# Attention scores from separately made queries and keys, in 64 by 64 quarters, in place of keys folded through both weights

**Profile.** The page is one execution under the profiler, slowest core; times in us unless marked ns, Lnnn a source line. Parts: engine busy times, 40 slices in busy tenths (PEclk is TensorE's granted clock), DMA queues, the critical chain, the costliest instruction groups (busy, mean ns, idle before and its releaser), DMA issues.

```text
span 1064.0 us, 32438 instructions
## 1 busy us (share of the span) xinstructions
PE 923.9 (87%) x10928; PEld 776.8 (73%) x10928; DVE 727.8 (68%) x2217; ACT 622.8 (59%) x1352; POOL 489.6 (46%) x584
## 2 busy tenths in 40 slices
PE   6899999999999999999999999985578988887910
PEld 5688788888888888888888888864566766766710
DVE  2976788788888888887888888764444444444438
ACT  3686767677676767676867677740243333443335
POOL 2612536436454364354543644344355555555520
PEclk8999999999999999999999999985688778898865
DMA  8000100101101011011010100000322222222149
GB/s 269 28 22 2 38 22 25 34 6 37 30 13 35 8 37 32 8 35 32 13 35 5 40 20 10 17 15 26 104 71 74 69 70 72 73 76 72 62 148 349
DMA packets 55856, 56.69 MB, mean 53 GB/s; under 512 B 7383, under 2 KB 48769, under 8 KB 55809
## 3 DMA queue, kind: packets, MB, share of 16 engines
q1 hardware_dynamic: 46192, 37.01, 11.6%
q0 software_dynamic: 8704, 17.97, 4.6%
q10 hardware_dynamic: 913, 1.15, 0.3%
HBM read 32.76 MB, written 23.36 MB: 53 GB/s over the span
## 4 chain that ended last, share of the span: by engine, by line
PE 69%; DVE 10%; issue 6%; another core or an unknown queue 4%; ACT 4%; DMA 3%; POOL 2%; ACTq 1%; SPq 1%; DVEq 1%; POOLq 0%
PE bank L856 11%; PE bank L860 9%; PE bank L857 9%; PE bank L983 8%; PE bank L972 7%; PE bank L1000 7%; PE bank L1138 6%; PE bank L955 4%; PE bank L1118 2%; DVE mx L1244 2%; PE bank L1141 2%; PE bank L928 2%; DVE pr L1246 2%; DMA vf<-mixed 1%
## 5 line engine op out<-in xcount | busy, mean ns | idle before, releaser
L856 PE MATMUL bank<-cTh,Ah 128*128 128x256 f32 x584 | 188.8, 323 | 18.3 <-ACT pr L812 8.4
L645 POOL DMA_INDIRECT mixed<-kf,ix_i x144 | 139.4, 968 | 131.0 <-DVE ix_i L1507 91.3
L735 ACT ACTIVATE pr<-pr 128x512 f32<-128x512 f32 x128 | 80.9, 632 | 195.1 <-DVE pr L1246 192.7
L678 ACT ACTIVATE kf<-bank 128x512 f32<-128x512 f32 x256 | 154.6, 606 | 5.3 <-PE bank L860 4.3
L860 PE MATMUL bank<-cTh,Al 128*128 128x256 f32 x512 | 145.6, 284 | 0.0
L857 PE MATMUL bank<-cTl,Ah 128*128 128x256 f32 x512 | 145.5, 284 | 0.0
L552 POOL DMA_INDIRECT slots<-zrow,slot_ix x120 | 121.8, 1015 | 35.2 <-issue 24.0
L1256 DVE TENSOR_TENSOR pr<-pr,ri 128x512 f32<-128x512 f32 x128 | 131.1, 1024 | 4.4
L983 PEld LDWEIGHTS bank<-wo_s,oT 128*128 128x128 f32 x1024 | 127.3, 196 | 8.6 <-ACT oT L731 3.1
L856 PEld LDWEIGHTS bank<-cTh,Ah 128*128 128x128 f32 x584 | 114.7, 196 | 25.2 <-issue 12.1
L983 PE MATMUL bank<-wo_s,oT 128*128 128x128 f32 x1024 | 128.3, 280 | 2.8 <-ACT oT L731 2.8
(11 more groups left out here) (197 smaller groups left out, 1968.7 us busy)
## 6 DMA issues: line engine op xcount, KB each, us to landing
kf<-slots SPq DMA_DIRECT2D x72, 130.0 KB
xs<-in_x_dram SPq DMA_DIRECT2D x16, 256.0 KB
c_in<-in_ctx_dram SPq DMA_DIRECT2D x16, 256.0 KB
kf<-mixed SPq DMA_DIRECT2D x8, 512.0 KB, 4.8
vf<-mixed SPq DMA_DIRECT2D x8, 512.0 KB, 5.1
out_dram<-xs SPq DMA_DIRECT2D x16, 256.0 KB, 4.3
mixed<-kf,ix_i POOLq DMA_INDIRECT x144
slots<-zrow,slot_ix POOLq DMA_INDIRECT x120
```

The source lines that it names most:

```text
L645: pool.indirect_dma_start(out=mixed, out_offset=bass.IndirectOffsetOnAxis(ap=ix_i[buf][:, j:j + 1], axis=0), in_=y_sb[buf][:, j, :], in_of ...
L678: act.activation(kfs[par][:, 2 * u:2 * u + 2, :], ring[gr.bank(name)].rearrange("p (h t) -> p h t", h=2), ACT.Copy).then_inc(act_ev, 1)
L856: pe.matmul(ps, lh, rh, start=True, stop=False)
```

**Timings so far.**

| | before |
|---|---|
| median of three runs | 1063.02 us (1061.27 to 1064.01) |
| profiled execution, its own time | 1065.76 us |
| its span | 1064.0 us |
| TensorE matmul busy | 923.9 us (87%) |
| VectorE busy | 727.8 us (68%) |
| ScalarE busy | 622.8 us (59%) |
| GpSimd busy | 489.6 us (46%) |
| chain that ended last, by engine | PE 69%, DVE 10%, issue 6%, ACT 4%, DMA 3% |
| 300 to 500 us: PE, DVE, ACT busy | 197.19, 164.97, 143.42 us of 200 |

**Computes.**

```python
qh = split_heads(q @ Wq)          # q = layernorm(x)
kh = split_heads(k @ Wk)          # k = v = ctx_1024
vh = split_heads(v @ Wv)
dots = jnp.einsum('bhid,bhjd->bhij', qh, kh) * SCALE
dots = jnp.where(mask[:, None, None, :], mask_value, dots)
dots = jnp.where(causal[None, None, :, :], mask_value, dots)
attn = jax.nn.softmax(dots, axis=-1)
out = jnp.einsum('bhij,bhjd->bhid', attn, vh)
out = out.transpose(0, 2, 1, 3).reshape(b, n, h * d)
return out @ Wo + bo
```

**Patch.** Queries and keys are made apart: four of the eight K units of a half group now multiply Wq with the normed inputs, the other four Wk with the context, so that there are as many products as before. The inputs too are then kept as a high and a low part. `scores` becomes 32 products of 64 features, 64 queries and 64 keys, which take the array's quarters in turn; for that the two heads of the second sequence stand swapped, and `attend` reads them so. Both seeds of the next pair now stand ahead of ScalarE's copy of K2, and TensorE waits for them before the last product of V1, ahead of the attention, in place of before the scores. The prologue loses `turn` and `fold`, splits the weights directly, loads x first, moves several small loads to another queue, and runs more warming products.

```diff
@@ TensorE, scores and attend
-                else:
-                    pe.wait_ge(seeded, 2 * n)
-                keys = kfs[par].rearrange("p (j two) t -> p two j t", two=2)
-
-                def block_product(b, h2, late_q, late_k):
-
-                    place, q, k = 64 * h2 + HS * (late_q ^ b), at + 64 * b + HS * late_q, at + 64 * b + HS * late_k
-                    return pe.matmul(banks[b][place:place + HS, :, HS * late_k:HS * late_k + HS],
-                                     zT[par][:, q:q + HS], keys[:, h2, :, k:k + HS],
-                                     start=False, stop=True, skip_group_check=True)
-
-                for b in range(2):
+                for j in range(H // 2):
                     for h2 in range(2):
-                        for late_q in range(2):
-                            block_product(b, h2, late_q, 0)
-                for h2 in range(2):
-                    for b in range(2):
-                        last = block_product(b, h2, 1, 1)
-                        if h2 == 1:
-                            last.then_inc(sc_ps, 1)
+                        for b in range(2):
+                            dims, place = slice(64 * h2, 64 * h2 + 64), slice(64 * (h2 ^ b), 64 * (h2 ^ b) + 64)
+                            toks = slice(at + 64 * b, at + 64 * b + 64)
+                            last = pe.matmul(s_ps[b][place, S * j:S * j + S], kfs[par][dims, j, toks],
+                                             kfs[par][dims, H // 2 + j, toks], start=False, stop=True,
+                                             skip_group_check=True)
+                            if j == H // 2 - 1 and h2 == 1:
+                                last.then_inc(sc_ps, 1)
...
-                                             pT[seq, j, place], start=True, stop=True, skip_group_check=True)
+                                             pT[seq, j, 64 * (h2 ^ b):64 * (h2 ^ b) + 64], start=True, stop=True, skip_group_check=True)
@@ TensorE, waits
+            def halves_free(gr, i, n, attends, scored):
+
+                if attends:
+                    heads_free(gr, i)
+                if scored:
+                    pe.wait_ge(seeded, 2 * n + 2)
...
-                    value_unit(gr, f"V{i}1", i, (lambda: heads_free(gr, i)) if attends else None)
+                    value_unit(gr, f"V{i}1", i, lambda: halves_free(gr, i, n, attends, not (last and i == GP - 1)))
@@ ScalarE
                         seed(n + 1, 0)
+                        seed(n + 1, 1)
                     if keyed:
                         key_unit(gr, f"K{i}2")
-                    if seeds:
-                        seed(n + 1, 1)
-                    if keyed:
                         key_unit(gr, f"K{i}3")
...
-                act.activation(zT[par][:, :], ps[:, 0:SUB], ACT.Copy).then_inc(act_ev, 1)
-                act.activation(cTh[par][:, :], ps[:, SUB:2 * SUB], ACT.Copy).then_inc(act_ev, 1)
+                act.activation(in_h[par][:, :, :], ps.rearrange("p (w t) -> p w t", w=2), ACT.Copy).then_inc(act_ev, 1)
@@ VectorE, input_unit
-                dve.tensor_tensor(cTl[par][:, :], ring[gr.bank(name)][:, SUB:2 * SUB], cTh[par][:, :].bitcast(F32),
-                                  ALU.subtract).then_inc(dve_ev, 1)
+                dve.tensor_tensor(in_l[par][:, :, :], ring[gr.bank(name)].rearrange("p (w t) -> p w t", w=2),
+                                  in_h[par][:, :, :].bitcast(F32), ALU.subtract).then_inc(dve_ev, 1)
@@ TensorE, key_unit
                 for a in range(2):
                     last = split_product(ring[gr.bank(name)][:, SUB * a:SUB * (a + 1)], Ah[:, 2 * u + a, :],
-                                         Al[:, 2 * u + a, :], cTh[par][:, :], cTl[par][:, :])
+                                         Al[:, 2 * u + a, :], in_h[par][:, src, :], in_l[par][:, src, :])
@@ prologue: TensorE, GpSimd
-            warm(9)
+            warm(23)
             pe.wait_ge(id_ok, 1)
-            for k in range(4):
-                turn(k)
-            warm(2)
-            pe.wait_ge(pro_ta, 3)
-            pe.wait_ge(pro_td, 1)
-            for k in (0, 2):
-                fold(k)
...
-            pool.wait_ge(ld_v, 16 * 7)
             prep(0)
```

More of the change, by code:

```diff
@@ L65, in unit_owner @@
     if name[0] == "P":
-        return (2, 1)
+        return (1, 1)
     if name[0] in "KVO":
@@ L143, in xattn_ffn_kernel @@
         SUB = 2 * P
-        zT = [sb(f"zT{i}", [P, SUB]) for i in range(2)]
-        cTh = [sb(f"cTh{i}", [P, SUB], F32R) for i in range(2)]
-        cTl = [sb(f"cTl{i}", [P, SUB], F32R) for i in range(2)]
+        in_h = [sb(f"in_h{i}", [P, 2, SUB], F32R) for i in range(2)]
+        in_l = [sb(f"in_l{i}", [P, 2, SUB], F32R) for i in range(2)]
+        Z, C = 0, 1
         Ah = sb("Ah", [P, H, D], F32R)
@@ L161, in xattn_ffn_kernel @@
         mask_t = sb("mask_t", [P, NP, S], BF16)
-        causal_t = sb("causal_t", [P, S])
         masks = (mask_b, mask_t)
@@ L209, in xattn_ffn_kernel @@
         idle_p = sb("idle_p", [P, 2 * GP])
-        wq_s = kf[:, 0:2, :]
-        wk_s = kf[:, 2:4, :]
+        wq_s = kf[:, 8:10, :]
+        wk_s = kf[:, 10:12, :]
         wv_s = kf[:, 12:14, :]
-        wT = kf[:, 8:12, :].rearrange("p (w a) (j n) -> p w (a j) n", w=2, n=P)
         mask_all = sb("mask_all", [P, 2, NP, S], U8)
@@ L257, in xattn_ffn_kernel @@
         w_r = [Ah[:, 4 * i:4 * i + 4, :].rearrange("p h d -> p (h d)") for i in range(DEEP)]
-        z_hi = [c[:, :] for c in (*cTh, *cTl)]
+        z_hi = [c[:, i, :] for c in in_h for i in range(2)]
         z_lo = [Al[:, 2 * i:2 * i + 2, :].rearrange("p h d -> p (h d)") for i in range(DEEP)]
@@ L281, in xattn_ffn_kernel @@
         ld_c = sem("ld_c")
-        ld_m, ld_v, ld_e, ld_x, ld_b = (sem(n) for n in ("ld_m", "ld_v", "ld_e", "ld_x", "ld_b"))
-        consts, id_ok, pro_t, pro_ta, pro_td, pro_m, pro_h, pro_l = (
-            sem(n) for n in ("consts", "id_ok", "pro_t", "pro_ta", "pro_td", "pro_m", "pro_h", "pro_l"))
+        ld_m, ld_v, ld_e, ld_x, ld_b, ld_o = (sem(n) for n in ("ld_m", "ld_v", "ld_e", "ld_x", "ld_b", "ld_o"))
+        consts, id_ok, pro_h, pro_l = (sem(n) for n in ("consts", "id_ok", "pro_h", "pro_l"))
         e1_ok = sem("e1_ok")
@@ L345, in by_seq, with chunk @@
             return pr[par][:, :, :].rearrange("p (j b) s -> p j b s", b=2)[:, :, b, :]
[L347 to L351, removed]
+        splits = [(w, a, 8 * w + 4 * a) for w in range(2) for a in range(2)]
+        def chunk(t, at):
+            return t[:, at:at + 4, :].rearrange("p j n -> p (j n)")
         FIN = GP + 1
@@ L370, in _ @@
         def _(sp):
+            sp.dma_start(xs[:, 0:GP, :], x_t[:, 0:GP, :]).then_inc(ld_x, 16)
             sp.dma_start(wq_s, Wq.rearrange("d (a n) -> d a n", a=2)).then_inc(ld_w[0], 16)
             sp.dma_start(wk_s, Wk.rearrange("d (a n) -> d a n", a=2)).then_inc(ld_w[1], 16)
-            sp.dma_start(xs[:, 0:GP, :], x_t[:, 0:GP, :]).then_inc(ld_x, 16)
             sp.dma_start(c_in[:, :, :], c_t[:, 0:GP, :]).then_inc(ld_c, 16)
             sp.dma_start(wv_s, Wv.rearrange("d (a n) -> d a n", a=2)).then_inc(ld_w[2], 16)
+            sp.wait_ge(ld_m, 16)
+            for two in range(2):
+                sp.dma_start(mask_all[:, two, :, :], mask_rows[two:two + 1, :, :].to_broadcast([P, NP, S])).then_inc(
+                    ld_m, 16)
+            sp.dma_start(rb_b[:, :], rb.rearrange("(a d) -> a d", a=1).to_broadcast([P, E])).then_inc(ld_v, 16)
+            sp.dma_start(rW_s[:, :], rW).then_inc(ld_v, 16)
             sp.dma_start(wo_s[:, :, :], Wo.rearrange("(j p) n -> p j n", p=P)).then_inc(ld_w[3], 16)
+            sp.dma_start(experts[0:3, :, 2 * HF + B2:], b2.rearrange("(a e) d -> a e d", a=1).to_broadcast([3, E, D])).then_inc(ld_v, 16)
             sp.dma_start(experts[:, :, 0:HF], W1.rearrange("e d f -> d e f")).then_inc(ld_e, 16)
@@ L519, in prep @@
                     ahead()
+                if isinstance(g, int) and g == 0:
+                    pool.wait_ge(ld_o, 16)
                 pool.tensor_tensor(rows, rows, bo_b[:, :].unsqueeze(1).to_broadcast([P, GP, D]),
@@ L655, in _ @@
             act.dma_start(vec_rows[E * FC + 1:E * FC + 2, :], ln_b.rearrange("(a d) -> a d", a=1)).then_inc(ld_v, 16)
[L656 to L664, removed]
+            act.dma_start(bo_b[:, :], bo.rearrange("(a d) -> a d", a=1).to_broadcast([P, D])).then_inc(ld_o, 16)
             def input_unit(gr, name, par):
@@ L679, in key_unit, with split_qk @@
                                ring[gr.bank(name)].rearrange("p (h t) -> p h t", h=2), ACT.Copy).then_inc(act_ev, 1)
[L682 to L692, removed]
+            def split_qk(w, a, at):
+                act.wait_ge(ld_w[w], 16)
+                act.activation(chunk(Ah, at), (wq_s, wk_s)[w][:, a, :], ACT.Copy,
+                               scale=1.0 if w else DH ** -0.5).then_inc(pro_h, 1)
             def split_v():
@@ L696, in split_v @@
                 act.activation(Vh[:, :, :], wv_s, ACT.Copy).then_inc(pro_h, 1)
```

(80 more changed lines are left out.)

**After the run.**

| | before | after |
|---|---|---|
| median (10 runs of each, taken together) | 1062.64 us (1060.16 to 1066.80) | 1153.47 us (1147.51 to 1159.06) |
| span of the profiled execution | 1064.0 us | 1155.8 us |
| its own time | 1065.76 us | 1157.54 us |
| mean granted TensorE clock | 0.913 | 0.89 |
| chain: PE, issue, DVE, ACT | 69, 6, 10, 4% | 61, 10, 9, 9% |

What follows compares the result with a forecast made beforehand. TensorE was taken as nearly full in the attention loop, held at one place per pair by ScalarE. 1063 + 22 (loop) - 5 (prologue) = 1080, taken as 1077 us for ScalarE's slack; 8 in 10 between 1050 and 1090.

Steps and rivals of the forecast that it cites:

- The scores fall from 1.43 to 1.09 us.: Attention loop: 64 new score instructions replace 24, 0.34 us less a pair, 22 us over 64 pairs if TensorE set all.
- The row maximum began 0.98 us after VectorE's last work; copy, subtraction and softmax set it.: Even pair shown: the row maximum starts long after the scores, so their saved 0.34 us doesn't help there.
- The earlier wait for the seeds (the copied masks) makes the loop 22 us longer, all told.: V1's last product: even pairs +0.8 us each, fourth +0.3, second -0.35; about +1.5 us a group over 15 groups.
- The prologue gives 5 us.: Prologue: 6 us less without folds and the wait of GpSimd's norm for a load; late small loads give back 1.
- Faster at 1037 us if the scores count in all pairs: Loop: ScalarE mostly reaches both seeds before V1's last product, 0.34 us saved in all 64 pairs; chance of faster 0.27.

**Why the prediction was wrong in its size.**

The direction (slower) was right; the forecast was 1077 us, in a range of 1050 to 1090, and the kernel took 1153.47 us.

**The main cause.** GpSimd sends rows with scatters, each with a descriptor-writing instruction (0.98 us). Where two of them lie beside the scores, in pairs 0 and 2 of each group, the signals of TensorE's products come late. The kernel before had 24 score instructions there: all went out, TensorE went on, and only the signal to VectorE was late (3.1 and 2.9 us after the scores' start, against 1.58 in pairs 1 and 3). The changed kernel has 64 there (32 products, two instructions each); after 41 to 44 TensorE stopped, in gaps of 0.4 to 0.5 us, and the scores took 3.4 us in place of 1.2. Pairs 0 and 2 became longer by 2.45 and 3.34 us, the other two by 0.7 and 0.6: 7.1 us a group. Moving the scatters away from the scores took 6.03 us a group out of those two pairs and nothing out of the same pairs of the kernel before. With the scatters moved in both kernels, the change costs 18.8 us (1111.54 against 1092.72) in place of 90.8: 72 us come from the meeting of the 64 score instructions with the scatters.

**The clock made it larger.** In the stretch that was looked at, TensorE was busy for 1.85 of 3.00 us during the stop, and the granted clock, 1.00 till then, fell to 0.66 over the next 5 us; the output projection took 3.19 us in place of 1.95. In pairs 12 to 59 of the changed kernel the lower level, 1.2 GHz, stands in pairs 0 and 2 alone. It gives its price: pair 0 took 11.54 us in the four groups without it, 1.37 more than in the kernel before; in the eight groups with 3.41 us of it pair 0 took 13.16. From pair 8 to the end of the attention loop the kernel ran 78.5 us at the lower level, before none, and with the scatters moved 37.5 us. By the 1.62 us for 3.41, an estimate, the 78.5 us cost some 37 of the 90.8 us lost.

Step by step:

- **"The scores fall from 1.43 to 1.09 us."** This is the step that failed. The new scores were priced by the attention's 64 instructions of the same form, whose row shows no delay. The rate itself was right: without a scatter the 64 took 1.16 us. But what runs on the other engines at that place was left out, and there they took 3.4 us. What the prediction put at 0.34 us less a pair, or at nothing in the pairs that it took softmax to set, was some 2 us more in two of four pairs, and the lower clock after it. Where no scatter runs and TensorE waits late for the seeds (the second group, with that wait moved back), a group took 41.8 us against 42.5 before: a gain of about 0.17 us a pair, half of what was forecast.
- **"The row maximum began 0.98 us after VectorE's last work; copy, subtraction and softmax set it."** The row was misread. VectorE had been done since 460.06 us, the scores' last product since 459.42, and the profile could name no better releaser than "remote" for the start at 461.03. An idle time whose end no row explains can be a signal that came late, and here it was: with the scatters moved in the kernel before, that signal comes 1.58 us after the scores' start in place of 3.10. So the row held the sign that something beside the scores delays their signal, and it was put down to VectorE.
- **"The earlier wait for the seeds (the copied masks) makes the loop 22 us longer, all told."** Moving that wait back, alone, took 20.1 us off (1153.47 to 1133.42), but that the two numbers meet is in part luck. The forecast had 0.8 us in each of pairs 0 and 2, 0.3 in pair 3 and none in pair 1. (It took the delayed product, the last one of the values ahead of the attention, to start at 466.39 us; its row says 466.62, and the 0.8 us are right from there.) In the changed kernel TensorE stood 0.79 us for the seeds in pair 1 and 0.31 in pair 3, and not at all in pairs 0 and 2, which its stops had made late already. And some of the 20.1 us is the clock: pair 0 had the lower level in two of twelve groups in place of eight.
- **"The prologue gives 5 us."** The first scores began 3.5 us earlier, at 26.1 in place of 29.6 us. Right in direction, 1.5 us short.
- **"Faster at 1037 us if the scores count in all pairs"** was the only other side considered. A stop of TensorE within the scores was in neither.

The rival that the quarter products of two row groups get in each other's way falls as the main cause: with the two groups one after the other, not in turn, the stops stayed, after 42 to 46 instructions, and the kernel took 1172.07 us. The Trainium skill, page "TensorEngine Tiling (Array Packing)", section Restrictions and Gotchas, says that different row tiles can't access the same PSUM bank at the same time. This case's trace shows no cost of that: both row groups write into the same banks, at different partitions, and the 64 instructions took 1.16 us, as long as the attention's 64, whose row groups write into different banks.

That the count matters is shown by the run without half of the scores: with 32 instructions the signals came as late (3.02 and 2.83 us) but TensorE didn't stop, and the kernel took 1082.82 us; at most 30 us of the 70.6 it gained are the time of the instructions left out. The Trainium skill, page "TensorE: Matmul & The Clock Gate", section "Architectural detail: the array is 16× 32×32, not 1× 128×128", gives TensorE's queue a depth of 64. The trace shows a stop after 41 to 44 score instructions; no run here shows which limit that is.

What stays open is the mechanism: how a scatter makes TensorE's signals late, whether by its descriptor-writing instruction or by the transfer that it starts, and what stops TensorE. That held-back completions fill up something is argued, not shown, and two rows don't fit its simplest form. With 32 score instructions TensorE sent out 46 to 50 instructions before the signal came and didn't stop. And in pair 1 of the kernel before, a scatter that started 0.92 us after the scores left their signal at 1.58 us, as in pair 3 without one, while in pair 1 of the changed kernel one that started 1.03 us after them moved it to 2.40. Another 18.8 us remain with the scatters moved; with the seed wait late as well, some 6 us (1098.79 against 1092.72), which weren't taken apart further.

**What to carry to other kernels.**

Price a block of small products at its place, not by a twin elsewhere: look at what GpSimd does beside it; here 64 small instructions in a row stopped beside two scatters, where 24 and 32 didn't. Where an engine starts late and no row explains the wait, ask what delays the signal, and look for it on all engines in that stretch; a late signal that costs nothing now can cost much once more work stands in its path. A stop of TensorE is paid twice if the granted clock falls behind it.

**What the runs showed of the hardware that was not expected.**

- Scatters on GpSimd (0.98 us of descriptor writing each) beside TensorE's products can make their signal late: with two of them the scores' signal came 3.1 us after their start, without them 1.58 us (24 instructions, weights of 128 by 32); 3.4 and 1.2 us (64 instructions of 64 by 64). A single one that started 0.92 us after the 24 didn't: 1.58 us. ScalarE's signal within a scatter wasn't late: VectorE started 0.03 us after ScalarE's copy.
- It isn't a matter of the scores alone: with four scatters in a row beside key products that pair took 2.04 us longer in one kernel and 2.20 us in the other.
- TensorE stopped after 41 to 44 of 64 such instructions, and after 42 to 46 where they went out more slowly (the first 43 in 1.61 us in place of 0.94); with 32 it didn't stop.
- 32 float32 products of 64 by 64 by 64 over the four quarters of the array, 64 instructions in the trace, took 1.16 us, with both row groups writing to the same banks; with one row group after the other, in pairs without a stop, 1.9 us.
